# Router weights loaded at the head, route results read one step later, and the last three half batches moved forward in a transformer block kernel

**Profile.** The page is one execution under the profiler, slowest core; times in us unless marked ns, Lnnn a source line. Parts: engine busy times, 40 slices in busy tenths (PEclk is TensorE's granted clock), DMA queues, the critical chain, the costliest instruction groups (busy, mean ns, idle before and its releaser), DMA issues. The chain is left out here.

```text
span 1163.7 us, 20490 instructions
## 1 busy us (share of the span) xinstructions
PE 990.4 (85%) x5994; PEld 571.0 (49%) x5995; DVE 780.8 (67%) x2460; ACT 570.9 (49%) x938; POOL 434.7 (37%) x568
## 2 busy tenths in 40 slices
PE   4898919998999989899889886515999999999995
PEld 2454403332333323333233321414888888888884
DVE  3657608887888888988988754775555555555552
ACT  1554406666666756657667486534333333333331
POOL 1333202222222425234252343261555555555553
PEclk9999959999999999999999987656999999999998
DMA  4486290446435475452755215641444444444443
GB/s 153 140 226 145 91 145 6 70 66 116 84 52 123 74 140 115 65 127 63 145 102 215 80 30 169 237 145 30 80 81 81 81 81 81 79 80 81 78 81 50
DMA packets 85692, 118.96 MB, mean 102 GB/s; under 512 B 16017, under 2 KB 60566, under 8 KB 83958
## 3 DMA queue, kind: packets, MB, share of 16 engines
q1 hardware_dynamic: 68918, 91.03, 33.6%
q0 software_dynamic: 16704, 27.08, 13.0%
HBM read 77.02 MB, written 39.53 MB: 100 GB/s over the span
## 5 line engine op out<-in xcount | busy, mean ns | idle before, releaser
L799 ACT ACTIVATE att_prob<-att_ps 128x384 f32<-128x384 f32 (+2 forms) x384 | 303.1, 813 | 202.0 <-PE att_ps L720 199.5
L600 PE MATMUL att_ps<-att_ks,att_qs 96*128 96x512 bf16 (+3 forms) x768 | 248.3, 336 | 62.8 <-DVE rte_wr L1449 26.4
L720 PE MATMUL att_ps<-att_qs,att_ks 98*128 98x512 bf16 (+3 forms) x768 | 240.7, 335 | 8.7 <-ACT att_prob L799 6.8
L1115 DVE CUSTOM_DVE_ANT_0 att_masked<-att_ps,mask 128x128 bf16<-128x128 f32 (+3 forms) x512 | 236.0, 482 | 16.2 <-PE att_ps L600 15.5
L993 POOL TENSOR_SCALAR_AFFINE_SELECT att_prob<-att_prob 128x256 f32<-128x256 f32 x256 | 108.3, 424 | 367.8 <-ACT att_prob L799 366.8
L600 PEld LDWEIGHTS att_ps<-att_ks,att_qs 96*128 96x128 bf16 x768 | 75.4, 98 | 279.0 <-issue 94.5
L1117 DVE TENSOR_REDUCE att_negmax<-att_ps 128x1 f32<-128x512 f32 x256 | 175.6, 686 | 30.9 <-PE att_ps L600 28.9
L697 PE MATMUL att_ps<-att_prob,att_vs 128*32 128x512 f32 (+3 forms) x1536 | 170.1, 516 | 1.1 <-POOL att_prob L993 0.6
L1727 POOL DMA_INDIRECT exp_gb<-batch_gates,exp_batch x71 | 70.0, 985 | 159.1 <-DVE exp_y L1744 86.0
L1718 POOL DMA_INDIRECT out<-exp_y,exp_token x71 | 112.6, 1586 | 35.1 <-issue 26.3
L1638 PE MATMUL exp_ps<-wuh,exp_xth 128*128 x284 | 119.4, 420 | 1.1 <-DVE exp_xtl L1749 1.1
(11 more groups left out here) (193 smaller groups left out, 1507.1 us busy)
## 6 DMA issues: line engine op xcount, KB each, us to landing
att_qs<-q_parts SPq DMA_DIRECT2D x96, 128.0 KB, 4.6
att_ks<-k_parts SPq DMA_DIRECT2D x96, 128.0 KB, 6.8
exp_x<-x_by_expert SPq DMA_DIRECT2D x71, 129.0 KB, 2.1
wu<-in_wu SPq DMA_DIRECT2D x8, 1024.0 KB, 8.4
q_parts<-prj_parts SPq DMA_DIRECT2D x16, 384.0 KB, 2.5
k_parts<-prj_parts SPq DMA_DIRECT2D x16, 384.0 KB, 2.6
prj_x<-in_x SPq DMA_DIRECT2D x8, 512.0 KB, 5.1
rte_x<-in_x SPq DMA_DIRECT2D x8, 512.0 KB, 5.9
```

The lines of the kernel that those rows point to most:

```text
L600: return nc.tensor.matmul(ps[:, bank, 0:n], qs[g][0:PRODUCTS * DH, head, qt * P:(qt + 1) * P], ks[g][0:PRODUCTS * DH, head, k0:k0 + n], st ...
L720: ins = nc.tensor.matmul(ps[:, bank, at:at + width], ks[g][0:ROWS, head, kt * P:(kt + 1) * P], qs[g][0:ROWS, head, q0:q0 + width], start=T ...
L799: nc.scalar.activation(prob[s % 2][:, head, 0:n], ps[:, ST + 2 * (c % 2):ST + 2 * (c % 2) + 2, :].rearrange("p a n -> p (a n)")[:, 0:n], A ...
L1115: return nc.vector.tensor_tensor_reduce(masked[v][:, 0:n], ps[:, bank, 0:n], keep["mask"][:, BLK - n:], -1.0, -MASKED, ALU.add, ALU.min, out)
```

**Timings so far.**

- time, median of 3 (lowest, highest): 1168.12 us (1163.41, 1169.02)
- profiled execution: own time, span: 1165.66 us, 1163.7 us
- busy PE, VectorE, ScalarE, GpSimd: 85%, 67%, 49%, 37%
- 112 to 140 us: PE busy, granted clock: 25.90 of 28.00 us, 1.00
- 140 to 720 us: PE, VectorE, ScalarE busy: 505.63, 454.44, 367.43 of 580 us
- 720 to 750 us: PE busy, granted clock: 16.64 of 30 us, 0.69
- 760 to 790 us: PE busy, granted clock: 0.59 of 30 us, 0.50
- 870 to 1163 us: PE busy, granted clock: 279.63 of 293 us, 0.99

**Computes.**

```python
mod = (silu(c) @ wmod).reshape(4, 6, 1, 256)
sa, ca, ga, sb, cb, gb = (mod[:, k] for k in range(6))      # ga, gb kept at least 0.25 from zero
h = layernorm(x) * (1 + ca) + sa
x = x + ga * causal_attention(h, wq, wk, wv, wo)            # 16 heads
h = layernorm(x) * (1 + cb) + sb
xn = rms_norm(h, scale)
scores, idx = top_k(xn @ w_router.T, 2); weights = softmax(scores)
for each token and each of its 2 experts:
    u, gate = split(xn @ w_up[e].T); down = (u * silu(gate)) @ w_down[e].T
x = x + gb * (h + sum(weights * down))
```

**Modification.** The loads of `wr` and `scol` are issued before the projection steps. In the loop, VectorE and ScalarE take route results one step later than before, and the route operations of a half batch lie further apart. Half batch 5 starts 8 steps earlier, with its scatters inside group 15. Half batch 6 starts in step 3 of group 15: the sums of its first 12 heads are inverted beside those of half batch 7, the last four heads' inverses go through the buffer of `wo`, and its output projection stands at steps 20 and 23. The high parts of the up weights of experts 2 and 3 are made by VectorE in group 15 instead of by ScalarE; other weight splits stand in other places.

```diff
 def first_step(h):
-    return STEPS * (2 * h + 3) + 14
-def halves_at(i, c, last=INSIDE):
+    return STEPS * (GROUPS - 1) + 3 if h == INSIDE else STEPS * (2 * h + 3) + 14 - 8 * (h == INSIDE - 1)
+def halves_at(i, c, last=INSIDE + 1):
     return [(h, STEPS * i + c - first_step(h)) for h in range(last) if 0 <= STEPS * i + c - first_step(h) < 3 * STEPS + 2]
-OP_AT, XT_AT, SC_AT, RK_AT = (16, 18), (32, 34), 38, 42
-AFTER = [("op", 6, 0), ("op", 6, 1), ("op", 7, 0), ("op", 7, 1), ("xt", 6, 0), ("xt", 6, 1), ("sc", 6), ("rk", 6),
+OP_AT, XT_AT, SC_AT, RK_AT = (17, 20), (36, 38), 41, 47
+AFTER = [("op", 7, 0), ("xt", 6, 0), ("xt", 6, 1), ("op", 7, 1), ("sc", 6), ("rk", 6),
          ("xt", 7, 0), ("xt", 7, 1), ("sc", 7), ("rk", 7)]
...
-        order += [("rk", h)] if rel == RK_AT else []
+        order += [("rk", h)] if rel == RK_AT - 2 * (h == INSIDE - 1) else []
...
+        with ExitStack() as soon:
+            sums_end = Pool(nc, soon, "end").sb("sums", [P, 2, H * BLK // P], F32)
...
+            def load_rc(h, heads):
                 b, u = divmod(h, 2)
                 for kc in range(KC):
                     some = min(H // KC, heads - kc * H // KC)
                     sp.dma_start(rc(h)[0:some * DH, kc], dram["recips"][b, u, kc * H // KC:kc * H // KC + some].unsqueeze(1).broadcast_to(
                         [some, DH, BLK])).then_inc(rt["rc_in"], 16)
+            def return_recips(h):
+                b, u = divmod(h, 2)
+                sp.wait_ge(rt["recip_ready"], h + 1)
+                sp.dma_start(dram["recips"][b, u].rearrange("h (a s) -> (h a) s", s=sums.shape[1]), sums[:]).then_inc(rt["recip_stored"], 16)
+                sp.wait_ge(rt["recip_stored"], 16 * (h + 1))
+                if h:
+                    sp.wait_ge(rt["chosen_ready"], h)
+                load_rc(h, H)
+            def last_recips():
+                heads, cols = H - HPG, H * BLK // P
+                parts = heads * BLK // cols
+                for u in range(2):
+                    sp.wait_ge(o_stored[u], FREE + 16 * OUTS * (GROUPS - 1))
+                    sp.dma_start(sums_end[0:parts, u], dram["sums"][B - 1, u, 0:heads].rearrange("h (a s) -> (h a) s", s=cols)).then_inc(rt["sums_in"], 16)
+                sp.wait_ge(rt["recip_ready"], INSIDE + 1)
+                for u in range(2):
+                    sp.dma_start(dram["recips"][B - 1, u, 0:heads].rearrange("h (a s) -> (h a) s", s=cols), sums_end[0:parts, u]).then_inc(
+                        rt["recip_stored"], 16)
+                sp.wait_ge(rt["recip_stored"], 16 * (INSIDE + 2))
+                sp.wait_ge(rt["chosen_ready"], INSIDE)
+                sp.wait_ge(rt["ms_ready"], 2 * INSIDE)
+                for u in range(2):
+                    load_rc(INSIDE + u, heads)
+            def load_last_rows(h, recips):
+                sp.wait_ge(rt["last_recip_ready"], h - INSIDE + 1)
+                for head in range(HPG):
+                    at = (HPG + head) * DH
+                    sp.dma_start(rc(h)[at:at + DH, 1, :], recips[2 * DH * head + DH:2 * DH * (head + 1), :]).then_inc(
+                        last_rc_in[h - INSIDE], 16)
...
             def begin_half(h):
+                b, u = divmod(h, 2)
+                sp.wait_ge(o_stored[u], FREE + 16 * OUTS * G * (b + 1))
+                sp.dma_start(sums[:], dram["sums"][b, u].rearrange("h (a s) -> (h a) s", s=sums.shape[1])).then_inc(rt["sums_in"], 16)
+                if h:
+                    sp.wait_ge(rt["ms_ready"], 2 * h)
+                sp.dma_start(ot_in[:], dram["o"][b, :, :, u * BLK:(u + 1) * BLK].rearrange("(c h) d s -> (h d) c s", c=KC)).then_inc(rt["ot_in"], 16)
+            def change_x(h):
                 b, u = divmod(h, 2)
                 if h:
                     store_base(h - 1)
                 if u == 0:
                     load_rows(b)
-                sp.wait_ge(o_stored[u], FREE + 16 * OUTS * G * (b + 1))
-                load_sums(h, h, H)
-                if h < INSIDE:
-                    sp.dma_start(ot_in[:], dram["o"][b, :, :, u * BLK:(u + 1) * BLK].rearrange("(c h) d s -> (h d) c s", c=KC)).then_inc(rt["ot_in"], 16)
                 load_x(h)
...
+            sp.dma_start(wr[:], dram["wr"]).then_inc(rt["small_in"], 16)
+            sp.dma_start(scol[:], dram["scale"]).then_inc(rt["small_in"], 16)
...
-                h = (i - 3) // 2 if i % 2 and i >= 3 else None
+                h = (i - 3) // 2 if i % 2 and 3 <= i < GROUPS - 1 else None
                 if i == GROUPS - 1:
-                    sp.wait_ge(o_stored[1], FREE + 16 * OUTS * i)
-                    load_sums(INSIDE + 1, INSIDE, 12)
-                    sp.wait_ge(rt["ms_ready"], 2 * INSIDE)
-                    return_recips(INSIDE + 1, INSIDE, 12)
+                    last_recips()
                     load_x(INSIDE + 1)
+                if h == INSIDE - 1:
+                    begin_half(h)
+                    return_recips(h)
                 store_out(g, b, 0)
+                if i == GROUPS - 1:
+                    load_last_rows(INSIDE, wo[:].rearrange("p c d -> p (c d)"))
+                    change_x(INSIDE)
+                    load_up(6)
                 if i % G == 1:
                     load_gate_row(i // G)
-                if h is not None:
+                if h is not None and h < INSIDE - 1:
                     begin_half(h)
                 if nxt:
                     store_maxima((g + 1) % G, i + 1)
+                if h is not None and h < INSIDE - 1:
+                    return_recips(h)
                 if h is not None:
-                    return_recips(h, h + (h == INSIDE), H)
-                if i == GROUPS - 1:
-                    load_up(6)
+                    change_x(h)
                 store_out(g, b, 1)
...
-            sp.dma_start(wr[:], dram["wr"]).then_inc(rt["small_in"], 16)
-            sp.dma_start(scol[:], dram["scale"]).then_inc(rt["small_in"], 16)
...
-            sp.wait_ge(rt["last_recip_ready"], 1)
-            for head in range(HPG):
-                at = (HPG + head) * DH
-                sp.dma_start(rc(INSIDE + 1)[at:at + DH, 1, :], out_sb[0][2 * DH * head + DH:2 * DH * (head + 1), :]).then_inc(rt["rc_in"], 16)
+            load_last_rows(INSIDE + 1, out_sb[0])
...
+                    quick = h == INSIDE - 1
+                    if rel == 27 or rel == 28:
+                        take_z(h, rel - 27)
                     if rel == XT_AT[0] or rel == XT_AT[1]:
                         take_transposed(h, rel // XT_AT[1])
-                    if rel == 33 or rel == 35:
-                        take_squares(h, rel // 35)
+                    if rel == 35 or rel == 37:
+                        take_squares(h, rel // 37)
                     if rel == 44 or rel == 45:
                         take_xn(h, rel - 44)
                     if rel == 46:
+                        copy_xn(h)
+                    if rel == (47 if quick else 50):
                         take_ratio(h)
-                    if rel == 47:
-                        copy_xn(h)
-                m = (STEPS * i + c - STEPS * (GROUPS - 2) - 14) // 2
-                if c % 2 == 0 and 0 <= m < 2 * KC:
-                    up_high(m)
-                m = (STEPS * i + c - STEPS * (GROUPS - 1) - 5) // 2
-                if c % 2 and 0 <= m < 2 * KC:
-                    if m == 0:
-                        act.wait_ge(pv_done[1], FREE + NU // 2 * (GROUPS - 1))
-                    up_high(2 * KC + m)
+                if i == GROUPS - 2 and c % 4 == 1 and c < 16:
+                    up_high(c // 4)
             deviation(0)
             steps(step)
...
             take_out(GROUPS - 1, 1)
             a, b = INSIDE, INSIDE + 1
             act.wait_ge(pv_done[0], FREE + NU // 2 * GROUPS)
-            for m in range(4 * KC, 6 * KC):
+            for m in range(4 * KC, 5 * KC):
                 up_high(m)
             for part in range(2):
                 take_z(a, part)
+            for m in range(5 * KC, 6 * KC):
+                up_high(m)
...
+                    start = 49 if h == INSIDE - 1 else 66
+                    if start <= rel < start + 2 * NB:
+                        scatter(h, rel - start)
+                for h, rel in halves_at(i, c, INSIDE):
+                    if rel == 24:
                         take_rstd(h)
                     if rel == 42:
                         take_rrms(h)
-                if i % G == G - 1 and c == 10:
+                if i % G == G - 1 and c == (4 if i == GROUPS - 1 else 10):
                     weigh_out(i // G)
             def take_v(g, b):
...
             for i in range(GROUPS):
                 body(i // G, i % G)
             a, b = INSIDE, INSIDE + 1
-            for m in range(5):
-                scatter(a - 1, m)
             take_rstd(a)
-            for m in range(5, 2 * NB):
-                scatter(a - 1, m)
-            pl.wait_ge(rt["rc_in"], 16 * (KC * 2 * B + HPG))
+            pl.wait_ge(last_rc_in[1], 16 * HPG)
```

(157 more changed lines are left out.)

2 lines of the change are left out of this document (removed).

**After the run.** Slower: a run takes 1.2% more time than it did.

The change made the kernel 1.2% slower: 1181.83 us against 1168.13 us, median of 4 runs each. The ratio is 1.0119, 95% interval 1.0076 to 1.0162. The forecast was 1134 us.

A forecast was written before the change was run, and what follows sets the result against it. Bounds: at the loop's entry the router weights' load, inside it VectorE's wait for the output projection, behind it half batch 6's chain, then GpSimd. Gains 25 + 3 + 6 = 34 us gave 1134 us, range 1122 to 1145.

The forecast's parts named there:

- The entry: Entry of the attention loop: early loads start it at about 150.5 instead of 175.05, worth 24 us plus one for clock.
- the middle one: Inside the loop: reading a step later removes most of VectorE's 13.6 us projection wait; 3 us reaches TensorE, with some doubt.
- VectorE's extra work in group 15: Group 15: VectorE's added work costs little, since its maxima are over by then; no size given.
- My strongest way to the other side: Start wait moves to stacks; crowded group 15 gives back more than the tail gains: 1175 us; slower got 0.02.
- The other half of that way: Loop entry: the start at 150 only moves the wait to the stacks, still landing until about 174 us.
- The tail: Behind the last group: half batch 6's scatters begin some 11 us earlier, of which 6 us is gained.
- the odds: Whole kernel: chances of 0.95 for faster, 0.03 for the same and 0.02 for slower.
- one term: Loop entry: the earlier start, 24 us plus one for the clock, 25 of the 34 us summed.

**Why the prediction was wrong.**

The main cause of the outcome is the route work of the first half batches inside the attention loop. With it put back to the old steps and the rest of the change kept, the ratio to the kernel before fell from 1.0119 to 0.9860, and the four odd groups that hold router scores from 157.4 to 134.7 us. In groups 1 to 12 together the whole change is 21.4 us longer than with the route work put back: TensorE stands still 42.8 us in place of 29.0, and is busy 387.0 us in place of 379.4 with nearly the same matmuls, at a lower clock.

The entry was right, and its size nearly so. I said that the attention loop would start at about 150.5 us instead of 175.05, and that this and the clock kept up were worth 25 us. It starts at 149.41, and group 0 ends 26.6 us earlier. With the two loads moved and nothing else, the kernel took 1148.12 us against 1170.11 beside it, ratio 0.9792: 22 to 24 us, since the later groups ran a little longer.

The step that failed is the middle one: that reading a route result a step later would take away most of VectorE's 13.6 us of waiting for TensorE, and give 3 us. Groups 1 to 12 became 20.4 us longer instead. The late read took all of that wait away, and put another in its place. Scores and route results share a ring of three PSUM banks. A result that is left standing for a step holds one of them, and TensorE then waited 10.9 us for the projection to be read, 6.4 us for the router scores to be read, and VectorE 68.3 us ahead of its maxima (27.2 before). I had read the wait on one side of the ring only. I also had taken the further spread of the route work as free. The late reads, and the places (the steps at which all the route work of half batches 0 to 4 stands), were tried apart: late reads at the old places cost 0.4% of the time of the kernel before, new places with reads in the step of the result 0.9%, both together 2.6%, which is 30 us.

Only a part of this is TensorE standing. Over groups 1 to 12 TensorE stood 8.0 us longer with the late reads alone, 4.9 us longer with the new places alone, and 13.8 us longer with both: these nearly add up. Its busy time did not: it changed by -2.3 us, by 0.1 us, and by 7.7 us with both. The lower level took 17 us more than with the route work put back (31 against 14), and half of that, 8.5 us, is an estimate of what running at half the clock costs there. So about two thirds of the 21.4 us are standing, one third is the lower clock, and what goes beyond the sum of the two parts is almost all clock, which I had looked at only at the entry. The four timed runs of the whole change have a mean granted clock of 0.923 to 0.932 over the kernel; with the old places, and early or late reads, it is 0.938 to 0.947, with the new places and early reads 0.931 to 0.936.

The router scores are 16 matmuls of 8 columns in 1.9 us. Before, they were followed by 3.4 us at 1.2 GHz in group 5. With the whole change the clock fell there right behind them, some 3 us later TensorE stood for their bank, wide score matmuls followed, and the lower level lasted 10.2 us. With the same places and the early read the clock didn't fall in that group. Over groups 3 to 12 the lower level took 31 us with the whole change and 7 to 14 us in the three kernels with early reads, old places or both, in one profile each. The Trainium skill, page TensorE: Matmul & The Clock Gate, section Part 1, says that the gate knows two levels, 1.2 and 2.4 GHz, set by how busy the engine has lately been. The trace agrees on the two levels: a matmul of 512 columns takes 0.38 us at 1.00 and 0.63 at 0.50. Why the clock is low for longer when new places and late reads meet stays open. The stand for the bank did not make it fall, since it began after the fall, and in group 7 TensorE stood 1.66 us for that bank at the full clock.

The prediction also said that VectorE's extra work in group 15 would cost little, since its maxima are over by then. Group 15 is 7.1 us longer. VectorE's load is unlikely to be the reason: VectorE itself stood idle for 3.19 us just ahead of the divide of half batch 6, until the last inverses had landed, which go over a reciprocal and a DMA. TensorE stood 6.80 us for that divide, and the exponentials behind it stood 10.38 us. No run took this divide alone out of group 15. My strongest way to the other side had named it, and its size of some 7 us would have been fair; I let it weigh nothing in the sum. The other half of that way, that the stacks would hold the start of the loop until about 174 us, did not come.

Group 13, of which I said nothing, is 20.6 us longer. The sums of half batch 5, now needed 8 steps earlier, were issued behind 5 MB of weights and took 12.2 us to land; TensorE stood 12.3 us in the group in place of 5.1. The rest, 13.5 us, is longer busy time, with the clock at 0.73 in place of 0.95. The lower level lasted 27.3 us there without a break, and had begun right behind the router scores of half batch 4, before the wait for the sums. With the weights issued behind the sums group 13 was 7.1 us shorter; the total didn't show it. Group 14, 4.0 us longer, wasn't looked into.

The tail was right in kind and a little small: 6 us expected, 8.1 measured. I had the reciprocal of half batch 7 move up by about 3 us; counted from the end of group 15 it moved up by 6.4 (7.0 us behind it before, 0.6 after). But counted with groups 13 to 15 the tail is worth nothing. With the loads at the head, half batches 5 and 6 forward, the route work of the others put back and the weights behind the sums, the ratio is 0.9813; with the two loads moved alone it is 0.9792.

Last, the odds. I gave 0.95 to faster because one term was large and sure. It was sure. The other parts touched a loop of 544 us that ran with TensorE busy nine tenths of the time, and a loss of a sixth over four of its groups, and of half in one, eats such a term.

**What to carry to other kernels.**

When work is moved between steps of a ring, ask of each entry how long its bank is held and who stands behind it, and not only whether its reader waits: a reader that comes later turns its own wait into one of the producer. Read a longer loop in two parts, the time that TensorE stands and the time that it is busy: if the busy time grows with the same matmuls (here from 379.4 to 387.0 us), look at the granted clock. Look for its falls behind bursts of matmuls with few columns, since it is the wide matmuls behind that pay. Time a large sure gain alone first (here 1148.12 us), so that the parts that ride with it have to show their own.

**What the runs showed of the hardware.**

TensorE's clock fell while the profile called TensorE busy: in group 5 it went to 0.50 right behind 1.95 us of matmuls with 8 columns each, with 4.29 to 5.00 us busy in each of the three stretches of 5 us behind it. With the whole change the stretches at the lower level lasted 3.4, 6.8 or 10.2 us in the odd groups up to 11, and 27.3 us in group 13.

Such a burst is not always followed by a fall. The eight profiles hold 40 bursts of router scores of half batches 0 to 4. With new places and late reads (the whole change, with the weights ahead of the sums or behind them) a low stretch of 6.8 to 27.3 us began within 1.3 us of the end of 9 of 10 bursts. In the six other kernels that happened behind 15 of 30, with 3.4 us in 14 cases and 6.8 in one. In the first ten TensorE stood 1.2 to 1.7 us for the bank of the scores; in the 30 others it stood at most 0.7 us for it. No run shows whether that makes the difference.

How often the clock falls also changed with work elsewhere: with the two loads moved alone and the route work untouched, the low stretches came in other groups than in the kernel before, 20.5 us of them over groups 3 to 12 in place of 10.2, and group 7 took 38.5 us instead of 35.6. So a group's length alone, in one profile, is not evidence below some 3 us.
